# One block for the last layer norm and the experts, with unit 0's GELU between the norm's halves

## The chip, the core and the metric

The kernel runs on one core of a Trainium2 chip. The core has four computing engines, each with its own instruction queue: TensorE (PE, with its weight loads as PEld), VectorE (DVE), ScalarE (ACT) and GpSimd (POOL). SyncE (SP) mostly issues transfers; ScalarE can issue them too. The engines wait for each other through semaphores, and each engine takes its instructions strictly in order. The metric is device time in microseconds of the whole program, the median of several runs.

## The reference, cut to what matters

The program computes, for x of shape 4 x 192 x 32 x 32 (batches, channels, 1024 positions):

- a group norm, a selective scan in four directions, its norm and GELU, added to x;
- a layer norm over the 192 channels, attention with 12 heads and a bias table, projected and added;
- a layer norm over the channels, z, and a mixture of four experts on z, added.

The change concerns the last line alone:

```
m = mean(v); s = var(v); z = (v - m) / sqrt(s + 1e-5)          # over the 192 channels
probs = softmax(z @ gate_w + gate_b)                            # four experts
masked = probs * (one of the two largest); masked /= sum(masked) + 1e-9
h = gelu(z @ w1[e] + b1[e]); y = h @ w2[e] + b2[e]              # 192 -> 768 -> 192, every expert
out = v + sum over e of masked[e] * y[e]
```

All experts are computed for all positions, in float32.

## The kernel before

The program runs as blocks one after the other: preparation, scan, attention's preparation, attention, the last norm (`layer_norm` called by `expert_norm`), and the experts (`experts`). A block ends on all engines before the next one starts.

Channels lie on the partitions, as two halves of 96; a *chunk* is 512 positions of one batch (`CH`), so there are eight chunks, two for each of the four batches.

**The norm (L916 to L1020).** For each chunk GpSimd adds the two channel halves (L1009), TensorE multiplies the sum with a matrix that averages over partitions (L950), VectorE subtracts the mean from both halves (L967, one instruction each), ScalarE squares both (L988), GpSimd adds the squares (L1013), TensorE averages again (L956), ScalarE takes Ln and then Exp with -0.5 (L995, L997), and VectorE multiplies both halves by it (L974). Chunks are interleaved by one step: the mean of chunk i stands ahead of the variance of chunk i - 1. Beside it SyncE loads all weights of the experts (L1806 to L1817), and after the second chunk of a batch it moves z within the on-chip memory to a second layout with 128 channels in `z_head` and the other 64, twice, in `z_tail` (L1821 to L1824). It waits for all of these at the block's end.

**The experts (L1834 to L2030).** A *unit* is one chunk and one expert; there are 32, in the order batch, chunk, expert. First TensorE turns the bias b1 (L1891) and computes the router's logits for all chunks (L1896); VectorE copies them with the router's bias (L1977), TensorE transposes them (L1902), VectorE collects them (L1982) and computes softmax, rank and gates in some 35 small steps (L1986 to L2005), with one Exp on ScalarE (L1951). Then, for each unit:

- `hidden`: six matmuls with the first 128 channels (L1912, the *heads*) and six with the other 64 (L1916, the *tails*) into six PSUM banks `psH`;
- ScalarE takes GELU with the bias from each bank into `hid` (L1962); `hid` has two buffers;
- `outputs`: four groups of six matmuls over the 768 hidden channels into two further banks `psE` (L1924); VectorE multiplies each group by the gate and accumulates (L2024), after it has set the accumulator to the gated b2 for a first expert (L2015, L2018).

After the fourth expert of a chunk TensorE transposes the accumulator back (L1933), VectorE adds the residual (L2028) and SyncE stores. In float32 every matmul shows as two records. What sets TensorE's order is the order of the code: `hidden` of the next unit stands ahead of `outputs` of the present one, but not across a batch's end, since the loop over batches starts with a `hidden` of its own:

```
for b in range(NB):
    hidden(b, 0, 0, b * (2 * EXPERTS), b * 2 + 1)
    for c in range(2):
        for e in range(EXPERTS):
            ...
            outputs(e, n)
        turn_back(b, c, n)
```

The Exp and Ln of the norm and the router need another function table on ScalarE than GELU does; a table load shows as `ACT_TABLE_LOAD`. ScalarE's GELUs stand in a loop over batches, whose body holds one table load.

## Time and profile before

| | us |
|---|---|
| median of 3 runs | 2836.12 (2835.49 to 2838.62) |
| the profiled execution | 2837.92, span 2836.1 |
| TensorE busy | 2257.4 (80% of the span) |
| VectorE busy | 2102.7 (74%) |
| ScalarE busy | 1333.2 (47%) |
| last norm's block, from its first issue to the experts' first matmul | 2249.92 to 2294.57 |
| first outputs of an expert | 2323.4 |

The span is from the first to the last instruction of one execution; the device time is a little longer. Busy shares are means over stages with different limits, so they are read by stage. A line of the timeline gives the start and the length in us of one or several like instructions, the engine, the line of the program, the tile written and the tile read; in brackets stands how long the engine stood idle before and which instruction ended that. PEclk is the granted clock of TensorE as a share of 2.4 GHz; it shows as 1.0 or 0.5, or a mean of both.

### The profile page before, as it was taken

What the parts mean: (1) busy time and instruction counts of PE and PEld (TensorE: products, weight loads), DVE (VectorE), ACT (ScalarE), POOL (GpSimd) and SP (SyncE); (2) the same over time, 40 slices, a digit from 0 to 9 for tenths busy, and PEclk for the clock granted to TensorE, in tenths of its full rate; (3) what the DMA queues carried; (4) which work ended last, traced back from release to release, by engine and by line L of the source; (5) the groups of instructions that cost most, each with busy time, mean ns of one, the idle gap of its engine ahead of it and who ended that gap; (6) DMA issues with size and microseconds to landing.
All of it is one profiled execution on the core that took longest, in us unless ns stands there. A gap on an engine that the chain in (4) does not pass through costs nothing. (4 is left out here: it accounts for less than half of the span.)

```text
span 2836.1 us, 33002 instructions
## 1 busy us (share of the span) xinstructions
PE 2257.4 (80%) x8796; PEld 805.2 (28%) x8796; DVE 2102.7 (74%) x2852; ACT 1333.2 (47%) x1870; POOL 1409.1 (50%) x726
## 2 busy tenths in 40 slices
PE   3666656666675766666688899999999879999999
PEld 1111101111110110111143133232332237667766
DVE  4999999999999999999775887787878542212212
ACT  3454444445444453544564277676767532222221
POOL 3999999999999899999755000000000210000000
PEclk9577777777667676777887799999999879999999
DMA  4444444544454454444436013113213420000000
GB/s 117 170 151 173 163 151 154 182 160 144 170 167 152 148 182 148 153 173 163 141 88 146 1 25 46 25 25 41 31 25 46 92 63 6 6 6 6 6 6 12
DMA packets 101851, 274.03 MB, mean 97 GB/s; under 512 B 17089, under 2 KB 32007, under 8 KB 101639
## 3 DMA queue, kind: packets, MB, share of 16 engines
q1 hardware_dynamic: 97600, 271.89, 33.2%
q8 instruction: 64, 1.05, 0.2%
q10 hardware_dynamic: 4078, 0.19, 0.1%
q14 instruction: 109, 0.89, 0.1%
HBM read 226.55 MB, written 41.22 MB: 94 GB/s over the span
## 5 line engine op out<-in xcount | busy, mean ns | idle before, releaser
L694 POOL TENSOR_TENSOR hs<-hs,c_rep 128x1024 f32<-128x1024 f32 x384 | 897.6, 2355 | 84.0 <-DVE hs L790 53.4
L480 PE MATMUL psU<-b_stack,b_sel 96*128 96x512 bf16 x640 | 309.0, 495 | 458.8 <-DVE hs L790 456.2
L1736 DVE TENSOR_REDUCE mx<-ps 128x1 f32<-128x512 f32 x864 | 539.4, 685 | 101.6 <-PE ps L1575 96.3
L1711 ACT ACTIVATE P<-ps 128x512 f32<-128x512 f32 x768 | 417.7, 599 | 233.0 <-PE ps L1587 208.9
L740 DVE TENSOR_TENSOR psU<-psU,dtu_rep 128x512 f32<-128x512 f32 x640 | 431.4, 679 | 32.2 <-PE psU L480 15.1
L609 ACT ACTIVATE decay<-dt_rep,a_neg 128x1024 f32<-128x1024 f32 x320 | 360.8, 1140 | 165.6 <-DVE hs L790 142.5
L448 PE MATMUL psY<-hs,state_sel 128*32 128x512 f32 x1572 | 424.7, 901 | 5.3 <-ACT du L586 3.6
L790 DVE TENSOR_TENSOR_SCAN hs<-decay,hs,psU 128x512 f32<-128x512 f32 x320 | 408.0, 1275 | 2.3
L790 DVE TENSOR_TENSOR_SCAN hs<-decay,psU 128x512 f32<-128x512 f32 x320 | 388.2, 1213 | 0.0
L1575 PE MATMUL ps<-ks,qs 96*128 96x512 bf16 x864 | 344.2, 402 | 18.4 <-PEq L1563 7.8
L480 PEld LDWEIGHTS psU<-b_stack,b_sel 96*128 96x128 bf16 x640 | 62.8, 100 | 983.4 <-DVE hs L790 879.4
L2024 DVE SCALAR_TENSOR_TENSOR acc<-psE,gate,acc 128x192 f32<-128x192 f32 x128 | 53.5, 418 | 382.5 <-PE psE L1924 379.5
L1587 PE MATMUL ps<-qs,ks 99*128 99x512 bf16 x768 | 293.8, 383 | 0.0
L1962 ACT ACTIVATE hid<-psH,b 128x512 f32<-128x512 f32 x192 | 114.4, 695 | 317.8 <-PE psH L1916 317.8
L1924 PE MATMUL psE<-w,hid 128*128 128x192 f32 x1536 | 257.1, 328 | 0.0
L609 ACT ACTIVATE psU<-dt_rep,a_neg 128x1024 f32<-128x1024 f32 x64 | 71.6, 1118 | 390.5 <-DVE hs L790 390.5
L1924 PEld LDWEIGHTS psE<-w,hid 128*128 128x128 f32 x1536 | 248.8, 190 | 21.2 <-ACT hid L1962 21.2
L1600 PE MATMUL psO<-P,v_now 128*32 128x512 f32 x1536 | 205.4, 607 | 0.0
L1912 PE MATMUL psH<-z_head,w_head 128*128 128x512 f32 x384 | 172.7, 600 | 2.5 <-ACT hid L1962 1.7
L1511 POOL TENSOR_TENSOR nm<-zero,top 128x32 f32<-128x32 f32 x13 | 3.3, 251 | 332.8 <-DVE top L1740 332.8
L1575 PEld LDWEIGHTS ps<-ks,qs 96*128 96x128 bf16 x864 | 83.8, 98 | 297.9 <-DVE mx L1736 235.7
L1519 POOL COPY v_now<-V 128x512 f32 (+1 forms) x15 | 9.0, 610 | 318.7 <-PE psO L1600 318.6
(235 smaller groups left out, 2361.2 us busy)
## 6 DMA issues: line engine op xcount, KB each, us to landing
c_rep<-bc_rows SPq DMA_DIRECT2D x132, 512.0 KB, 4.7
dt_rep<-dt_rows SPq DMA_DIRECT2D x99, 512.0 KB, 4.6
dtu_rep<-dt_rows SPq DMA_DIRECT2D x99, 512.0 KB, 6.3
b_rep<-bc_rows SPq DMA_DIRECT2D x33, 512.0 KB, 6.3
dt_rows<-dt SPq DMA_DIRECT2D x33, 384.0 KB, 3.3
dt_rows<-soft SPq DMA_DIRECT2D x33, 384.0 KB, 3.4
qs<-qk_parts SPq DMA_DIRECT2D x90, 128.0 KB, 6.2
ks<-qk_parts SPq DMA_DIRECT2D x90, 128.0 KB, 6.7
```

The source lines that it names most:

```text
L448: m = pe.matmul(psY[BLK * j:BLK * j + BLK, c, :], s.state_sel[:], hs[:, h_slot(ui, 3 * trip + j), CH * c:CH * c + CH], start=(trip == (fir ...
L480: pe.matmul(psU[:, q % UR, :], s.b_sel[:, r, nq, :], b_stack[:, p, CH * pos:CH * pos + CH], start=True, stop=True).then_inc(b_spread, 1)
L609: nc.scalar.activation(decay_of(t, r), dt_rep[:, rep_slot(ui, j), :].rearrange("p (c l) -> p c l", c=2), ACT.Exp, scale=s.a_neg[:, col:col ...
L694: pool.tensor_tensor(h, h, c_rep[:, nq, :], ALU.mult).then_inc(hc_ready, 1)
L740: v.tensor_tensor(u, u, dtu_rep[:, rep_slot(ui, j), CH * pos:CH * pos + CH], ALU.mult).then_inc(dbu_ready, 1)
L790: v.tensor_tensor_scan(h, da, db, init, ALU.mult, ALU.add).then_inc(scan_done, 1)
L1575: m = pe.matmul(ps1[:, bank, :], qs[0:KQ, hg, head, 128 * qt:128 * qt + 128], ks[0:KQ, hg, head, CH * c:CH * c + CH], start=True, stop=not ...
L1587: m = pe.matmul(ps2[:, bank, :], ks[0:KM, hg, head, 128 * kt:128 * kt + 128], qs[0:KM, hg, head, CH * qc:CH * qc + CH], start=True, stop=n ...
L1600: m = pe.matmul(psO[32 * head:32 * head + 32, :], v_now[:, kt, GH * hg + head, :], P[:, kt % 2, head, :], start=(kt == 0), stop=(kt == KT ...
L1711: nc.scalar.activation(P[:, kt % 2, head, :], ps2[:, bank, :], ACT.Exp).then_inc(exp_done, 1)
L1736: v.reduce_max(mx[:, slot, u:u + 1], ps1[:, (slot * MAXES + u) % R, :], AX.X).then_inc(max_done, 1)
L1924: m = pe.matmul(psE[:, tt % 2, 0:D], hid[:, e % 2, t, 128 * tt:128 * tt + 128], w2[:, e, t, :], start=(t == 0), stop=(t == HT - 1))
```

## The change

The norm and the experts become one block, `ffn`, and `layer_norm`, `expert_norm` and `experts` go.

- ScalarE issues the weights of w1 and of three experts' w2 at the start of the attention, into the memory that held the input x (now declared over 128 partitions). SyncE loads b1, the router's weights, b2 and the last expert's w2 in the merged block.
- z moves to its second layout chunk by chunk, with a semaphore for each. The norm's subtraction, square and scaling take both halves in one instruction.
- TensorE takes the norm's matmuls from the fourth mean and the third variance on between the heads of units 0 and 1; the norm now uses the two banks of `psE`, so that `psH` is free for the hidden layers. The router follows unit 1, and the hidden layer of unit 2 follows the router.
- ScalarE takes the GELUs of unit 0 after the norms of chunks 0 to 3, and those of unit 1 after the norms of chunks 4 to 7.
- The unit loop runs two units ahead throughout, with three `hid` buffers, and the ranking is done in a few wide steps with masks that GpSimd makes.

On TensorE before, at the end of the norm and the start of the experts (`lf_` tiles are the norm's; `w` with `_head` or `_tail` is the expert's first weight, `w` alone the second):

```order
L950 MATMUL lf_ps_mean<-lf_both,average 96x512
L956 MATMUL lf_ps_var<-lf_sq,average 96x512 x2
L942 UNCONDITIONAL_BRANCH
L1883 UNCONDITIONAL_BRANCH
L1891 MATMUL psE<-ident,b_rows 128x24
L1896 MATMUL psH<-Zf,gate_w 32x512 x16
L1902 MATMUL psH<-ident,logit_t 128x128 x8
L1912 MATMUL psH<-z_head,w_head 128x512 x6
L1916 MATMUL psH<-z_tail,w_tail 128x512 x6
L1912 MATMUL psH<-z_head,w_head 128x512 x6
L1916 MATMUL psH<-z_tail,w_tail 128x512 x6
L1924 MATMUL psE<-w,hid 128x192 x24
```

On TensorE now, from the start of the merged block (`norm_work_f` holds what the norm averages, `X` is the memory that now holds the weights):

```order
L1831 MATMUL psE<-norm_work_f,average 96x512
L1887 MATMUL psH<-ident,b_rows 128x24
L1831 MATMUL psE<-norm_work_f,average 96x512
L1837 MATMUL psE<-norm_work_f,average 96x512
L1831 MATMUL psE<-norm_work_f,average 96x512
L1837 MATMUL psE<-norm_work_f,average 96x512
L1854 MATMUL psH<-z_head,X 128x512
L1831 MATMUL psE<-norm_work_f,average 96x512
L1854 MATMUL psH<-z_head,X 128x512
L1837 MATMUL psE<-norm_work_f,average 96x512
L1854 MATMUL psH<-z_head,X 128x512
L1831 MATMUL psE<-norm_work_f,average 96x512
```

The first three means and two variances still stand together, but the fourth mean (the first row with `norm_work_f` after a `z_head` row) and all later ones now stand behind a head of unit 0, and so behind the transfer of the first chunk.

On TensorE now, from the tails of unit 1 on (unit 1's first four heads have one or two norm matmuls behind each, as unit 0's have one):

```order
L1863 MATMUL psH<-z_tail,X 128x512 x6
L1901 MATMUL psE<-Zf,gate_w 32x512 x16
L1907 MATMUL psE<-ident,norm_work_f 128x128 x8
L1854 MATMUL psH<-z_head,X 128x512 x6
L1863 MATMUL psH<-z_tail,X 128x512 x6
L1872 MATMUL psE<-X,hid 128x192 x24
L1854 MATMUL psH<-z_head,X 128x512 x6
L1863 MATMUL psH<-z_tail,X 128x512 x6
```

The tails of unit 1 are followed by the router's 16 matmuls and 8 transposes, the hidden layer of unit 2, the outputs of unit 0, and then hidden layer and outputs in turn.

On ScalarE before, the end of the norm, the router's Exp and the first unit's loop (`lf_sq`, `lf_dev` are the norm's squares and inverse deviations):

```order
L997 ACTIVATE lf_dev<-lf_dev 96x512
L988 ACTIVATE lf_sq<-Zf 96x512 x2
L995 ACTIVATE lf_dev<-lf_ps_var,eps 96x512
L997 ACTIVATE lf_dev<-lf_dev 96x512
L995 ACTIVATE lf_dev<-lf_ps_var,eps 96x512
L997 ACTIVATE lf_dev<-lf_dev 96x512
L942 UNCONDITIONAL_BRANCH
L1948 UNCONDITIONAL_BRANCH
L1951 ACTIVATE pr<-pr 128x128
L1952 UNCONDITIONAL_BRANCH
L1958 ISA
L1961 ISA
```

On ScalarE now, the fourth and later chunks (`norm_work_f` is both, by its slots):

```order
L1937 ACTIVATE norm_work_f<-psE,eps 96x512
L1939 ACTIVATE norm_work_f<-norm_work_f 96x512
L1937 ACTIVATE norm_work_f<-psE,eps 96x512
L1939 ACTIVATE norm_work_f<-norm_work_f 96x512
L1931 ACT_TABLE_LOAD
L1931 ACTIVATE hid<-psH,b 128x512 x6
L1950 ACT_TABLE_LOAD
L1923 ACTIVATE norm_work_f<-Zf 96x1024 x2
L1937 ACTIVATE norm_work_f<-psE,eps 96x512
L1939 ACTIVATE norm_work_f<-norm_work_f 96x512
L1923 ACTIVATE norm_work_f<-Zf 96x1024
L1937 ACTIVATE norm_work_f<-psE,eps 96x512
```

Six GELUs with a table load ahead and one behind now stand between the inverse deviation of chunk 3 and the square of chunk 4.

The diff, cut to its core:

```diff
+W2_HELD = 3
+WEIGHT_DMAS = 3 * EXPERTS + W2_HELD
...
-def layer_norm(nc, s, src, dst, tag, after=None):
...
+                for e in range(EXPERTS):
+                    act.dma_start(s.w1_head[:, e, :], w.w1[e, 0:128, :]).then_inc(s.weights_in, 16)
+                    tail = w.w1[e, 128:D, :].rearrange("p (j o h) -> p j o h", o=2, h=128)
+                    for o in range(2):
+                        act.dma_start(s.w1_tail[TAIL * o:TAIL * o + TAIL, e, :, :], tail[:, :, o, :]).then_inc(s.weights_in, 16)
+                for e in range(W2_HELD):
+                    act.dma_start(s.w2[:, e, :, :], w.w2[e].rearrange("(t p) d -> p t d", p=128)).then_inc(s.weights_in, 16)
                 half_of(0, 0, 0, None)
...
-def expert_norm(nc, w, s):
...
-def experts(nc, w, s):
+def ffn(nc, w, s):
...
+        STEPS = 2 * NB
+        NORMS, HIDS, AHEAD = 4, 3, 2
+        UNITS_F = NB * 2 * EXPERTS
+        TURN = (2, 3, 4, 5, 0, 1)
...
+                sp.dma_start(b1_rows[:], w.b1.rearrange("e (t p) -> (e t) p", p=128)).then_inc(b1_in, 16)
+                for n in range(STEPS):
+                    b, cs = n // 2, slice(CH * (n % 2), CH * (n % 2) + CH)
+                    sp.wait_ge(normed, n + 1)
+                    sp.dma_start(z_head[0:HC, b, cs], Z[:, b, 0, cs]).then_inc(moved[n], 16)
+                    sp.dma_start(z_head[HC:128, b, cs], Z[0:128 - HC, b, 1, cs]).then_inc(moved[n], 16)
+                    for o in range(2):
+                        sp.dma_start(z_tail[TAIL * o:TAIL * o + TAIL, b, cs], Z[128 - HC:HC, b, 1, cs]).then_inc(moved[n], 16)
...
+                    if n == 2:
+                        sp.dma_start(w2_last[:], w.w2[EXPERTS - 1].rearrange("(t p) d -> p t d", p=128)).then_inc(w2_in, 16)
...
+                def add_halves(n):
+                    if n >= NORMS:
+                        pool.wait_ge(normed, n - NORMS + 1)
+                    y = part(s.Y, n)
+                    pool.tensor_tensor(work[:, n % NORMS, 0, :], y[:, 0, :], y[:, 1, :], ALU.add).then_inc(both_ready, 1)
+                def add_squares(n):
+                    pool.wait_ge(squared, n + 1)
+                    q = work[:, n % NORMS, :, :]
+                    pool.tensor_tensor(q[:, 0, :], q[:, 0, :], q[:, 1, :], ALU.add).then_inc(sq_ready, 1)
+                add_halves(0)
+                add_halves(1)
+                pool.memset(gate_w[:], 0.0).then_inc(cleared, 1)
+                pool.memset(gate_b[:], 0.0).then_inc(cleared, 1)
+                for n in range(STEPS):
+                    add_squares(n)
+                    if n + 2 < STEPS:
+                        add_halves(n + 2)
...
-                pe.sem_inc(e_ready, CT + START)
+                pe.sem_inc(e_ready, START)
...
+                def mean(n):
+                    pe.wait_ge(both_ready, n + 1)
+                    if n:
+                        pe.wait_ge(centred, n)
+                    pe.matmul(psE[0:HC, 0, :], s.average[:], work[:, n % NORMS, 0, :], start=True, stop=True).then_inc(mean_ready, 1)
+                def variance(n):
+                    pe.wait_ge(sq_ready, n + 1)
+                    if n:
+                        pe.wait_ge(log_ready, n)
+                    pe.matmul(psE[0:HC, 1, :], s.average[:], work[:, n % NORMS, 0, :], start=True, stop=True).then_inc(var_ready, 1)
+                def norm_piece(i):
+                    if i % 2 == 0 and i // 2 + 3 < STEPS:
+                        mean(i // 2 + 3)
+                    elif i % 2:
+                        variance(i // 2 + 2)
+                def hidden(u):
+                    b, c, e = unit(u)
+                    if e == 0:
+                        pe.wait_ge(moved[2 * b + c], 4 * 16)
+                    for i, t in enumerate(TURN):
+                        pe.wait_ge(h_done, u * HT + i + START)
+                        if t == 0:
+                            pe.wait_ge(summed, 1 + max(0, (u - AHEAD) // EXPERTS))
+                        pe.matmul(psH[:, t, :], s.w1_head[:, e, 128 * t:128 * t + 128],
+                                  z_head[:, b, CH * c:CH * c + CH], start=True, stop=False)
+                        if u == 0 and i < 4:
+                            norm_piece(i)
+                        if u == 1 and i < 4:
+                            norm_piece(4 + 2 * i)
+                            norm_piece(5 + 2 * i)
...
+                mean(0)
+                pe.wait_ge(b1_in, 16)
+                pe.transpose(psH[:, 1, 0:EXPERTS * HT], b1_rows[:], s.ident[0:EXPERTS * HT, 0:EXPERTS * HT]).then_inc(b1_turned, 1)
+                mean(1)
+                variance(0)
+                mean(2)
+                variance(1)
+                pe.wait_ge(s.weights_in, WEIGHT_DMAS * 16)
+                pe.wait_ge(b1_turned, 2)
+                hidden(0)
+                hidden(1)
+                pe.wait_ge(normed, STEPS)
+                pe.wait_ge(gate_in, 5 * 16)
...
                 m.then_inc(logits, 1)
                 pe.wait_ge(logits_taken, 2)
...
                 m.then_inc(logits_turned, 1)
+                pe.wait_ge(w2_in, 16)
+                hidden(2)
                 pe.wait_ge(gates_ready, 1)
...
-                for b in range(NB):
-                    hidden(b, 0, 0, b * (2 * EXPERTS), b * 2 + 1)
-                    for c in range(2):
-                        for e in range(EXPERTS):
-                            n = b * (2 * EXPERTS) + (c * EXPERTS + e)
-                            if e + 1 < EXPERTS:
-                                hidden(b, c, e + 1, n + 1, b * 2 + (c + 1))
-                            elif c == 0:
-                                hidden(b, 1, 0, n + 1, b * 2 + 1)
-                            outputs(e, n)
-                        turn_back(b, c, n)
+                for u in range(UNITS_F):
+                    if 0 < u < UNITS_F - AHEAD:
+                        hidden(u + AHEAD)
+                    outputs(u)
+                    if unit(u)[2] == EXPERTS - 1:
+                        turn_back(u)
...
+                def square(n):
+                    act.wait_ge(centred, n + 1)
+                    nc.scalar.activation(work[:, n % NORMS, :, :], part(Z, n), ACT.Square).then_inc(squared, 1)
+                def evict(u):
+                    e = unit(u)[2]
+                    if u >= HIDS:
+                        act.wait_ge(e_ready, (u - HIDS + 1) * CT + START)
+                    for i, t in enumerate(TURN):
+                        act.wait_ge(h_ready, u * HT + (i + 1))
+                        nc.scalar.activation(hid[:, u % HIDS, t, :], psH[:, t, :], ACT.Gelu,
+                                             bias=b1[:, HT * e + t:HT * e + t + 1]).then_inc(h_done, 1)
+                def invert(n):
+                    act.wait_ge(var_ready, n + 1)
+                    d = work[:, n % NORMS, 1, :]
+                    nc.scalar.activation(d, psE[0:HC, 1, :], ACT.Ln, bias=s.eps5[0:HC, :]).then_inc(log_ready, 1)
+                    act.wait_ge(log_ready, n + 1)
+                    nc.scalar.activation(d, d, ACT.Exp, scale=-0.5).then_inc(dev_ready, 1)
+                nc.scalar.preload_act_table_set("natural_log_exp_and_others")
+                square(0)
+                square(1)
+                for n in range(STEPS // 2):
+                    invert(n)
+                    if n < 2:
+                        square(n + 2)
+                act.wait_ge(b1_turned, 2)
+                evict(0)
+                nc.scalar.preload_act_table_set("natural_log_exp_and_others")
+                square(4)
+                square(5)
+                for n in range(STEPS // 2, STEPS):
+                    invert(n)
+                    if n + 2 < STEPS:
+                        square(n + 2)
+                evict(1)
                 act.wait_ge(own, 2)
+                nc.scalar.preload_act_table_set("natural_log_exp_and_others")
                 nc.scalar.activation(pr[:], pr[:], ACT.Exp).then_inc(exp_ready, 1)
-                with act.Fori(0, NB, 1) as b:
...
+                for u in range(2, UNITS_F):
+                    evict(u)
...
+                def centre(n):
+                    v.wait_ge(mean_ready, n + 1)
+                    v.tensor_tensor(part(Z, n), part(s.Y, n), psE[0:HC, 0, :].unsqueeze(1).broadcast_to([HC, 2, CH]),
+                                    ALU.subtract).then_inc(centred, 1)
+                def scale(n):
+                    v.wait_ge(dev_ready, n + 1)
+                    v.wait_ge(centred, n + 1)
+                    z = part(Z, n)
+                    d = work[:, n % NORMS, 1, :]
+                    v.tensor_tensor(z, z, d.unsqueeze(1).broadcast_to([HC, 2, CH]), ALU.mult).then_inc(normed, 1)
...
+                centre(0)
                 v.wait_ge(b1_turned, 1)
-                v.tensor_copy(b1[:], psE[:, 0, 0:EXPERTS * HT]).then_inc(b1_turned, 1)
+                v.tensor_copy(b1[:], psH[:, 1, 0:EXPERTS * HT]).then_inc(b1_turned, 1)
+                centre(1)
+                for n in range(STEPS):
+                    scale(n)
+                    if n + 2 < STEPS:
+                        centre(n + 2)
...
+                v.wait_ge(masks, 2 + EXPERTS)
+                step(v.tensor_tensor(wins[:], pr[:].unsqueeze(3).broadcast_to([128, TT, EXPERTS, EXPERTS]),
+                                     pr[:].unsqueeze(2).broadcast_to([128, TT, EXPERTS, EXPERTS]), ALU.is_ge))
+                step(v.tensor_tensor(wins[:], wins[:], upper[:].unsqueeze(1).broadcast_to([128, TT, EXPERTS, EXPERTS]), ALU.mult))
...
-        s.X = held_x.enter_context(nc.sbuf_tensor("X", [HC, NB, 2, L], F32))
+        area = held_x.enter_context(nc.sbuf_tensor("X", [128, NB, 2, L], F32))
+        s.X = area[0:HC, :, :, :]
...
+        ffn(nc, w, s)
         held_x.close()
...
-            expert_norm(nc, w, s)
-            experts(nc, w, s)
```

## Rows read from the trace of the kernel before

**Rows 1.** Stage windows: start:end, length, busy (records) by engine, PEclk, DMA share, GB/s

```profile
2249.90:2294.50 44.60, 27.18 (x32) 6.62 (x32) 20.48 (x32) 20.56 (x33) 20.12 (x18) 0.59 0.82 209
```

**Rows 2.** Chain of waits in order of time: start, length, engine, tile, line, count

```profile
2294.84 5.54 PE psH L1896 x32
2300.40 1.42 DVE logit_t L1977 x2
2301.87 1.82 PE psH L1902 x8
...
2304.51 7.59 PE psH L1912 x12
...
2323.48 8.00 PE psE L1924 x48
```

**Rows 3.** Timeline, norm's first chunk: start, length, engine, line, out<-in, count [idle before]

```profile
2250.06 2.48 POOL L1009 TENSOR_TENSOR lf_both<-Y 96x512 f32<-96x512 f32 x2
...
2251.37 2.32 PE L950 MATMUL lf_ps_mean<-lf_both,average 96*96 96x512 f32 x4 [2.46 <-POOL lf_both L1009]
...
2252.50 2.50 DVE L967 TENSOR_TENSOR Zf<-Y,lf_ps_mean 96x512 f32<-96x512 f32 x4 [2.88 <-PE lf_ps_mean L950]
...
2256.37 1.10 PE L956 MATMUL lf_ps_var<-lf_sq,average 96*96 96x512 f32 x2 [2.68 <-POOL lf_sq L1013]
...
2257.50 0.68 ACT L995 ACTIVATE lf_dev<-lf_ps_var,eps 96x512 f32<-96x512 f32 x1 [1.32 <-PE lf_ps_var L956]
```

**Rows 4.** Timeline, three of the eight variance matmuls

```profile
2271.17 2.02 PE L956 MATMUL lf_ps_var<-lf_sq,average 96*96 96x512 f32 x2 [0.40 <-POOL lf_sq L1013]
...
2278.80 2.02 PE L956 MATMUL lf_ps_var<-lf_sq,average 96*96 96x512 f32 x2 [0.39 <-POOL lf_sq L1013]
...
2282.30 2.02 PE L956 MATMUL lf_ps_var<-lf_sq,average 96*96 96x512 f32 x2 [1.48 <-POOL lf_sq L1013]
```

**Rows 5.** Timeline, last chunk's scaling and transfers; then SyncE's wait: total, times, longest

```profile
2285.74 1.29 DVE L974 TENSOR_TENSOR Zf<-Zf,lf_dev 96x512 f32<-96x512 f32 x2 [2.21 <-ACT lf_dev L997]
...
2288.27 1.50 SPq L1824 DMA_DIRECT2D z_tail<-Zf  x2
...
SPq L1827 <- DMA z_tail<-Zf: 3.4, 1, 3.4
```

**Rows 6.** Chain of waits, hidden layers inside the first batch and at its border

```profile
2380.85 5.15 PE psH L1912 x12
2386.00 2.78 PE psH L1916 x12
...
2438.01 5.15 PE psH L1912 x12
...
2454.55 8.00 PE psE L1924 x48
```

**Rows 7.** Timeline of ScalarE around a table load, and the first six GELUs

```profile
1414.37 0.63 ACT L632 ACTIVATE decay<-decay 96x512 f32<-96x512 f32 x1
1415.02 1.28 ACT L646 ACT_TABLE_LOAD   x1
...
2314.55 3.58 ACT L1962 ACTIVATE hid<-psH,b 128x512 f32<-128x512 f32 x6
```

**Rows 8.** Groups by line, wide operations: busy, mean ns | idle before

```profile
L1254 ACT ACTIVATE norm_work<-X 96x1024 f32<-96x1024 f32 x8 | 8.5, 1057 | 13.4 <-DVE X L1315 13.4
...
L1736 DVE TENSOR_REDUCE mx<-ps 128x1 f32<-128x512 f32 x68 | 42.7, 684 | 7.8 <-PE ps L1575 7.6
```

**Rows 9.** Stage window inside the attention's preparation (columns as in rows 1)

```profile
1442.00:1493.00 51.00, 41.92 (x137) 23.10 (x135) 42.82 (x48) 38.00 (x54) 30.28 (x23) 1.00 0.40 109
```

**Rows 10.** Timeline: SyncE's first weight issue, first after them; ScalarE's first Exp of the attention

```profile
2249.92 0.37 SPq L1806 DMA_DIRECT2D w_head<-in_L_ffn_w_dram  x1
...
2261.53 2.04 SPq L1811 DMA_DIRECT2D b_rows<-in_L_ffn_b_dram  x1
...
1591.70 0.60 ACT L1711 ACTIVATE P<-ps 128x512 f32<-128x512 f32 x1 [46.70 <-PE ps L1587]
```

289 lines of the change are left out of this document (86 added, 203 removed).

## The prediction

> **What bounds the kernel now.** I read the stage windows first, then the chain of waits from the last norm to the end, then the timeline of that norm line by line. The reader should see three things. First, the last norm is a stage of its own: from 2249.9 to 2294.5 us TensorE holds 32 matmul records, the granted clock is 0.59 in the mean (half is 1.2 GHz, full 2.4) and the DMA share 0.82 [rows 1]. Second, the chain then runs without overlap: router logits from 2294.84, their copy, their transposes, the hidden layers of the first two units from 2304.51, and the first expert outputs at 2323.48 [rows 2]. Third, from there on the chain is TensorE alone; one unit is 5.15 + 2.78 us of hidden layer and 8.00 us of outputs [rows 2, 6]. So what bounds the last 512.6 us (2323.48 to the span's end, 2836.1) is TensorE's own work, and the change can win only in the 73.56 us between the start of the norm's block at 2249.92, where SP issues its first weights [rows 10], and 2323.48.
>
> **The sum is made as a new length for that stretch.** Let t run from the start of the merged block.
>
> Step A, to the first scaled chunk: POOL's add 1.24 (2.48 for two), mean 1.13 (2251.37 to the subtraction's start at 2252.50), subtraction 1.25 (four halves in 2.50), square 1.06, POOL's add 1.24, variance 1.13 (2256.37 to 2257.50), Ln 0.68, Exp 0.63, scaling 1.29, and 0.4 for the hand-overs: t = 10.1 [rows 3, 5, 7, 8]. The second mean now also stands behind the transfer and transpose of b1; the first subtraction ends only at 3.7 us, so I charge nothing; if b1 lands later than that, the second chunk is late by the difference, and the first is not.
>
> Step B, four transfers bring the chunk to where the hidden layer reads it. Before, with chunks twice as wide, the scaling ended at 2287.03, the last issue at 2289.77, and SP waited 3.4 us more: 6.1 us [rows 5]. That is the upper bound; the bare 3.4 us is the lower. I take 5.1, nearer to the upper, since the issues stay four: t = 15.2. TensorE stands here, and behind this wait on its queue stand the third to fifth norm pieces, so DVE's fourth subtraction waits as well.
>
> Step C, unit 0's hidden layer with four norm matmuls between its heads, up to its first finished tile: 5.15 + 4 x 0.85 + 0.75 = 9.3, t = 24.5. The norm matmuls' operands are ready as they come up, by the same durations.
>
> Step D, what the title names. ScalarE does a table load 1.28, six GELUs 3.58, a table load 1.28, the square of chunk 4 at 1.06, then POOL's add 1.24 and hand-overs 0.2 [rows 3, 7, 8]: 8.6, t = 33.1. TensorE does its tails, one head of unit 1 and one mean, and stands for some 4.9 us before the variance of chunk 4. Nothing covers this wait.
>
> Step E, variances of chunks 4 to 7. Before, two chunks took 7.63 us (2271.17 to 2278.80) and the last one 3.5 [rows 4]. In the new order the last variance waits also for a subtraction, a square and a POOL add that follow the scaling of chunk 5, in turn: 7.6 + 5.0 = 12.6, t = 45.7.
>
> Step F, last variance 0.85, two heads 1.72, tails 2.78: t = 51.0. The last scaling ends at 49.6, covered.
>
> Step G, logits: eight groups of 0.43, 3.4 at the full clock (5.54 before), 0.3, the copy 1.42, transposes 1.0 (1.82 before) [rows 2]: t = 57.2. Unit 1's GELUs go on beside it.
>
> Step H, unit 2's hidden layer 7.93 [rows 6]: t = 65.1.
>
> These use the full clock wherever TensorE counts. It will not be had throughout. At 2304.51 the heads took 7.59 us where they take 5.15 later [rows 2, 6]: a surcharge of 2.44 for work that begins at half clock and goes over to the full one. TensorE begins thus three times here: after the wait of B, after that of D, and after the exchange of G. Three times 2.44 is 7.3: t = 72.4.
>
> Last, the gates. The ranking's 24 small steps become four operations on 512 elements, which I price at 0.68 each as the 512-wide reduction, plus smaller ones; the softmax's Exp now needs its own table load of 1.28. I get about 8.6 us from the logits' copy to the gates instead of 10.0, and then an estimated 2 us for the four steps that fill the accumulator with the bias, narrower than the reduction at 0.68 [rows 8]. Unit 2's hidden layer covers 7.9 of it, and two PSUM banks some 4 us more; TensorE loses about 0.6: **t = 73.0**. Without H as its cover the wait would be nearer 8 us.
>
> After this point the new kernel has less to do than the old: unit 2's hidden layer is done (7.93), and at the three batch borders, where two units' hidden layers took 16.54 us (2438.01 to 2454.55) instead of 15.86, the loop runs two units ahead and the 0.68 goes: 2.0 [rows 6]. The rest is 512.6 - 7.93 - 2.0 = 502.7. New stretch 73.0 + 502.7 = 575.7, old 586.2: **10.5 us less**. The profiled execution took 2837.92 us, its span 2836.1; so 2827.4 for that execution, and from the median of the runs, 2836.12, about **2826 us**.
>
> Costed at nothing: the 15 weight transfers that ScalarE issues at the attention's start. SP issued these weights, with the one for the last expert, in 11.6 us (2249.92 to 2261.53), and ScalarE's first Exp there comes after 46.70 us of standing [rows 10]; that idle time hides the issue, and without it the cost would be the 11.6. Moving the weights wins nothing by itself either, since the scaling ended 25 us after their issue [rows 5, 10]. Wider subtractions, squares and scalings: one instruction for two halves, within 0.1 us each way [rows 3, 8].
>
> **Where the skill speaks against it.** Between an Exp at 1414.37 (0.63 long) and the table load at 1415.02 lie 0.02 us, and the load takes 1.28 [rows 7]. The Trainium skill ("ScalarE: Activation LUTs", What ACT_TABLE_LOAD costs) adds a drain of about 1380 ns to each switch and advises (Rules for kernel authors) doing all of one table set before changing to another, which this change does not do. By that rule three loads on the path (two in D, one ahead of the softmax's Exp) would cost an estimated 4.1 us more, 2830; the trace agrees with the load's length and shows no drain around it.
>
> **Rivals.** (1) The clock stays full: t = 65.1 + 0.6, 2818. For it: in the stage from 1442 to 1493 us, where norm matmuls stand between other matmuls as they will here, the granted clock is 1.00 at a busy share of 0.82 [rows 9]. Against it: 0.59 in the norm alone [rows 1], and the long wait of D.
> (2) The clock stays at half through the two mixed units. Then C costs 8.6 more, the variances in E 1, F 5.4, G 3.3 and H 2.4: 20.7 instead of 7.3, 2839: within what can't be told from no change. For it: from its second variance on the norm's matmuls, nearly back to back, took 2.02 us where the first took 1.10, and never came up again [rows 1, 3, 4]. Against it: six of each ten matmuls here are the hidden layer's, which brought it up at 2304.51. The skill's rule that TensorE should be fed without idle stretches between bursts ("TensorE: Matmul & The Clock Gate", Why this matters for your kernels) points this way.
> (3) Slower: the same, and the half clock goes on into the unit outputs. Place: TensorE from unit 2 on; price: each us of work costs one more, 8 for a unit's outputs; it decides once some 3 us of outputs run so, and 2847 if all of unit 0's do. Against it: hidden layer and outputs back to back hold the full clock without a break [rows 2, 6].
> (4) ScalarE stands for a while at every table switch on the path, three times. The rows leave 0.02 us before the one load and bound the rest of the switch below 0.1 [rows 7], so three cost at most 0.3 and the time is 2826; more could come only where this trace has no such switch, with DVE or TensorE waiting on its result.
> That the overlap doesn't come about at all (the first transfers held up until the whole norm is done) I give nothing: each chunk has its own semaphore.
>
> **How the numbers follow.** Forecast 0.55, its own band 2822 to 2831; (1) 0.14; (2) 0.20; (3) 0.07; (4) 0.04. A measurement here tells 0.2% (5.7 us) from no change. The forecast, (1) and (4) lie below 2830.4: faster 0.73; (2) same 0.20; (3) slower 0.07. The range, 2818 to 2838, leaves out (3), half of (2) and a little of (1).
>
> **What would show it.** The first head of unit 0 near t = 15; a gap in TensorE of about 5 us after one head and one mean of unit 1, ended by POOL's add of squares; two table loads around the first six GELUs; first outputs near t = 73; from there 15.9 us a unit, with no longer one at batch borders; the attention stage as long as before. The forecast is wrong if the granted clock in t = 15 to 60 is near 1.0 or near 0.5, or if the wait for the first chunk's transfers is not 4 to 6 us.

## The result, and the profile after

The changed kernel takes 2826.05 us (median of 6 runs, 2822.91 to 2829.64), the kernel before beside it 2838.70 (6 runs, 2835.49 to 2843.81): 0.9957 of the time, 95% interval 0.9943 to 0.9971, which is 12.2 us less. A second measurement gave 0.9970 [0.9958, 0.9982], 8.5 us less. The forecast was 2826 us, 10.1 less than the median it started from. The profiled execution took 2822.91 us, its span 2821.2.

All times t below run from the block's first row, SP's issue of b1 at 2245.46. From there to the span's end it is 575.7 us; before it was 586.2: 10.5 less, as forecast. Most of it is unit 2's hidden layer (7.9 us), which now stands ahead of the first outputs. These still come 2.4 us earlier in the block (71.2 for 73.6), of which the wait for the gates takes back some 1.3, and the three batch borders give about 1.5.

The stages come first, as windows of the trace (busy us and instructions of each engine, TensorE's granted clock, DMA share, GB/s); they answer [rows 1]:

```profile
core 0: us, PE busy (x) PEld busy (x) DVE busy (x) ACT busy (x) POOL busy (x), PEclk, DMA share, GB/s
2245.40:2261.90 16.50, 7.88 (x12) 2.09 (x12) 7.01 (x6) 6.97 (x8) 9.90 (x10) 0.69 0.12 33
2261.90:2273.60 11.70, 11.70 (x26) 4.74 (x28) 4.87 (x5) 3.57 (x5) 4.74 (x3) 0.85 0.39 112
2273.60:2282.30 8.70, 3.69 (x13) 1.05 (x9) 1.22 (x1) 8.15 (x10) 1.35 (x2) 1.00 0.57 144
2282.30:2295.30 13.00, 9.03 (x17) 3.10 (x17) 5.13 (x5) 5.83 (x8) 6.16 (x6) 0.87 0.28 78
2295.30:2302.50 7.20, 7.20 (x18) 2.51 (x18) 2.30 (x2) 4.21 (x6) 1.27 (x5) 0.76 0.51 141
2302.50:2316.60 14.10, 12.57 (x66) 5.04 (x64) 7.16 (x21) 6.43 (x10) 0.00 (x0) 1.00 0.02 7
```

The six rows are A with B, C, D, E, F, and G with H. Where before TensorE had 32 matmul records in 44.6 us at a clock of 0.59, it now works through C and F without a gap, stands 4.6 us in D, and has the full clock from G on.

The chain of waits of the changed kernel answers [rows 2, 6]:

```profile
2261.88 2.04 PE psH L1854 x2
...
2273.63 1.28 ACT L1931
2274.93 3.58 ACT hid L1931 x6
2278.53 1.28 ACT L1950
...
2280.95 1.27 POOL norm_work_f L1801
2282.27 1.79 PE psE L1837 x2
...
2295.29 1.15 PE psE L1837 x2
2296.43 3.37 PE psH L1854 x4
2299.80 2.78 PE psH L1863 x12
2302.57 3.62 PE psE L1901 x32
...
2439.68 1.08 PE psH L1882 x8
2440.76 5.15 PE psH L1854 x12
2445.91 2.78 PE psH L1863 x12
2448.68 8.00 PE psE L1872 x48
...
2571.33 5.15 PE psH L1854 x12
```

Read from the top: the first head of unit 0, ScalarE's load, six GELUs and load, GpSimd's addition and the variance of chunk 4, the variance of chunk 7, the last two heads (four records) and the tails of unit 1, the logits. After the turning back that ends a batch (2439.68) one unit's hidden layer stands ahead of the outputs, where two stood before. The last row is the same place one batch later.

TensorE's timeline shows two stands on that way, ahead of the last variance and in the logits' exchange, and at its end what is left of the wait for the gates:

```profile
2295.29 1.15 PE L1837 MATMUL psE<-norm_work_f,average 96*96 96x512 f32 x2 [2.75 <-POOL norm_work_f L1801]
2296.22 3.57 PE L1854 MATMUL psH<-z_head,X 128*128 128x512 f32 x4
...
2302.51 3.64 PE L1901 MATMUL psE<-Zf,gate_w 96*32 96x512 f32 x32
2307.68 1.09 PE L1907 MATMUL psE<-ident,norm_work_f 128*128 128x128 f32 x8 [1.53 <-DVE norm_work_f L1995]
2308.61 5.32 PE L1854 MATMUL psH<-z_head,X 128*128 128x512 f32 x12
...
2316.63 4.17 PE L1872 MATMUL psE<-X,hid 128*128 128x192 f32 x24
2321.43 2.22 PE L1872 MATMUL psE<-X,hid 128*128 128x192 f32 x12 [0.64 <-DVE acc L2043]
2323.89 2.22 PE L1872 MATMUL psE<-X,hid 128*128 128x192 f32 x12 [0.24 <-DVE acc L2043]
```

### The profile page after: what moved, and what is told of

Same layout as the page of the kernel before. It is cut to its first block and busy times, and to the rows that moved or that the text cites. A ratio compares the mean times of both kernels' runs of the same rounds, so it can differ in the third digit from the quotient of the medians.

```text
span 2821.2 us, 32741 instructions
## 1 busy us (share of the span) xinstructions
PE 2234.7 (79%) x8796; PEld 799.2 (28%) x8796; DVE 2099.9 (74%) x2817; ACT 1333.8 (47%) x1863; POOL 1412.6 (50%) x732
## 5 line engine op out<-in xcount | busy, mean ns | idle before, releaser
L1872 PE MATMUL psE<-X,hid 128*128 128x192 f32 x1152 | 193.9, 328 | 0.9 <-DVE acc L2043 0.9
L1872 PEld LDWEIGHTS psE<-X,hid 128*128 128x128 f32 x1152 | 186.5, 190 | 18.9 <-ACT hid L1931 16.7
L1854 PE MATMUL psH<-z_head,X 128*128 128x512 f32 x384 | 175.1, 602 | 6.0 <-DMA z_tail<-Zf 5.7
```

What stands on the lines that cost most here:

```text
L1854: pe.matmul(psH[:, t, :], s.w1_head[:, e, 128 * t:128 * t + 128], z_head[:, b, CH * c:CH * c + CH], start=True, stop=False)
L1872: m = pe.matmul(psE[:, tt % 2, 0:D], hid[:, u % HIDS, t, 128 * tt:128 * tt + 128], w2_of(e, t), start=(t == 0), stop=(t == HT - 1))
```

## The experiments

All start from the changed kernel unless it says otherwise. Each t is a row's start less that of the block's first row in the same trace.

| kernel | block starts | first head | last variance | logits | first outputs | block to end | ratio to before |
|---|---|---|---|---|---|---|---|
| before | 2249.92 | | | | 73.6 | 586.2 | |
| changed | 2245.46 | 16.4 | 49.8 | 57.1 | 71.2 | 575.7 | 0.9957 |
| changed, again | 2246.68 | 17.3 | 51.6 | 58.7 | 72.9 | 577.4 | 0.9970 |
| GELU after all norms | 2251.30 | 15.9 | 44.4 | 60.8 | 74.9 | 579.4 | 0.9976 |
| that, logits first | 2247.39 | 17.4 | 45.4 | 50.1 | 73.6 | 578.5 | 0.9968 |
| halves on TensorE | 2247.63 | 19.2 | 57.7 | 64.9 | 79.0 | 583.6 | 0.9981 |
| waits filled | 2244.19 | 17.2 | 48.9 | 56.1 | 70.2 | 574.7 | 0.9963 |
| subtraction first | 2245.61 | 17.9 | 49.2 | 54.7 | 68.9 | 573.5 | 0.9939 |
| short norm, logits first | 2247.91 | 16.9 | 37.7 | 41.5 | 65.1 | 569.9 | 0.9948 |
| weights in the block | 2244.81 | 20.8 | 54.4 | 61.6 | 75.7 | 580.3 | 0.9991 |
| before, weights early | 2251.26 | | | | 73.4 | 586.1 | 1.0001 |
| that short norm, filled | 2253.43 | 17.0 | 39.2 | 43.0 | 63.7 | 568.6 | 0.9940 |
| gates without cover | 2254.22 | 16.0 | 50.7 | 57.9 | 65.1 | 587.1 | 1.0002 |
| means ahead | 2250.63 | 19.5 | 34.2 | 38.2 | 58.9 | 563.8 | 0.9918 |

The block's start lies between 2244.2 and 2254.2, though eleven of the fourteen do the same work ahead of it (the exceptions are the kernel before and the two with moved weights). Most of this spread is there long before the block: ScalarE's first Exp of the attention starts anywhere from 1586.1 to 1595.6, and from it to the block's start pass 656.7 to 659.8 us (658.2 in the kernel before, 659.0 in the changed one). The stretch behind it can be compared to about 2 us (575.7 and 577.4 for the same kernel), the ratios to about 0.0013 each way.

### The changed kernel again

> The changed kernel itself once more, beside the others. The merged block of the first profile began 4.5 us earlier than the norm's block of the kernel before (2245.46 and 2249.92), though nothing ahead of it is changed but the weights' issue. Theory (that is the spread from one execution to the next, which all of these profiles show, 2244 to 2251): the block's start differs from 2245.46 by a us or more, while the stretch from the block's start to the span's end is 575.7 within 0.5, and the ratio to the kernel before lies near 0.996. Rival (the change shortens what is ahead of its block): the start lies at 2245.5 within 0.5 again, and the ratio near 0.9945.

Start 2246.68, 1.2 later; ratio 0.9970 [0.9958, 0.9982]. The stretch is 577.4, not 575.7 within 0.5: it spreads by more than expected. The 4.5 us ahead of the block in the first profile lie within the spread of the starts in the table. The two ratios' intervals overlap, so the two measurements can't be told apart.

### The title's step taken away

```
-  evict(0)                 # ScalarE, between the norms of chunks 3 and 4
-  preload_act_table_set("natural_log_exp_and_others")
   (the norms of chunks 4 to 7)
+  evict(0)
   evict(1)
```

> Only the first unit's GELU is moved: ScalarE takes the norms of all eight chunks first, then the GELUs of units 0 and 1, with one table load between; TensorE takes the remaining norm matmuls between unit 0 and unit 1. Theory of the prediction (the two loads and six GELUs are paid on the norm's chain with nothing beside them, and what they let go ahead is only unit 1's heads): the variance of chunk 4 comes 6.1 us earlier (two loads of 1.28 and six GELUs of 3.58), so the last variance starts near t = 43.7 instead of 49.8; after it var, Ln, Exp, load, first GELU make t = 48, unit 1's heads and tails 8 us more, t = 56 to 58 where the logits begin, against 57.1 measured with the interleaving. So 1 us less to 1.5 more in all, 2825 to 2828: the interleaving is worth about nothing. Rival: the interleaving is what wins, since unit 1's heads and tails lie beside the norm of chunks 4 to 7; then the logits begin 3 us or more later than t = 57.1 and the kernel takes 2830 or more.

The last variance came at 44.4, as the theory had it (43.7), and yet the logits came 3.7 us later than in the changed kernel (2.1 against its repetition). The theory failed. TensorE's timeline says why:

```profile
2295.72 2.02 PE L1837 MATMUL psE<-norm_work_f,average 96*96 96x512 f32 x2 [2.69 <-POOL norm_work_f L1801]
2301.17 8.21 PE L1854 MATMUL psH<-z_head,X 128*128 128x512 f32 x12 [3.43 <-ACT hid L1930]
2309.32 2.85 PE L1860 MATMUL psH<-z_tail,X 64*128 64x512 f32 x12
```

Unit 1's heads wait for the last Exp, a load and a GELU, and then begin at half clock: 8.21 us (granted clock 0.64 from 2301 to 2309) where unit 2's take 5.32. In the block the interleaving is worth 2 to 4 us here: it feeds TensorE during the last four norms. The ratios' intervals overlap, so the whole times alone don't show it.

### Logits ahead of unit 1

```
   hidden(0); remaining norm matmuls
+  logits
-  hidden(1); logits; transposes
+  hidden(1): heads; transposes of the logits; tails
```

> As the kernel with all norms first, and the router's logits stand ahead of unit 1's heads, their transposes behind these heads. Theory (the chain from the last norm to the first outputs is a row of steps that only wait for one another, so what is put beside another step is won in full): the copy of the logits (1.4) and nearly the whole gate chain (9.75 from the transposes) lie beside units 1 and 2, the logits themselves (3.6 at full clock, up to 6.8 at half) run while ScalarE loads its table and takes unit 0's GELUs (4.9): first outputs near t = 67 to 69 instead of 72.0, 3 to 5 us less than the changed kernel, 2821 to 2823. Rival: the gates come late again, since the softmax's Exp stands behind unit 1's GELUs on ScalarE and a table load: then outputs wait 2 us or more for the gates and the gain is under 2 us.

The outputs came at 73.6, not 67 to 69, and the block is 1 to 3 us longer than the changed kernel's instead of 3 to 5 shorter. The logits began later than the sum had them (50.1), after 2.69 us of standing, and took 6.52 us instead of 3.64; and unit 1's heads stood behind them on TensorE's queue, so that all of it lay on the path, where the theory had it beside the load and the GELUs. The rival's wait for the gates was there too, at 1.2 us.

### GpSimd's additions of halves taken away

```
-  POOL: work = y[:, 0] + y[:, 1];  PE: matmul(mean, average, work)
+  PE: matmul(mean, average, y[:, 0], start); matmul(mean, average, y[:, 1], stop)
```

> GpSimd's addition of the two halves goes: TensorE averages both halves in two accumulating matmuls. Theory (the first scaling took 2.21 us because it reads two SBUF operands while GpSimd's addition of halves reads two as well, and one of them stands until the other is done): with no such addition near it, the first scaling takes 1.22 and every GpSimd addition 1.26; the first scaled chunk comes at t = 9.6 to 10.4 instead of 11.8 (1.24 for the first addition and 1.0 for the scaling less, one matmul of 0.4 to 1.0 more). Rival (the 2.21 is the scaling's own, of its first use or of the wide operand): it stays near 2.2 with nothing beside it, and the chunk comes near t = 11. In both the later norm has 8 matmuls of 0.85 to 1.0 more on TensorE, partly in waits; the whole kernel within 3 us of the changed one, either way.

ScalarE's squares of the last four chunks now also wait for the scaling four chunks before, which frees their buffer. In the changed kernel, VectorE's scalings and GpSimd's additions of halves read:

```profile
2251.32 1.22 DVE L1968 TENSOR_TENSOR Zf<-Y,psE 96x1024 f32<-96x1024 f32 x1 [2.08 <-PE psE L1831]
2251.53 1.26 POOL L1796 TENSOR_TENSOR norm_work_f<-Y 96x512 f32<-96x512 f32 x1
...
2254.93 1.26 POOL L1796 TENSOR_TENSOR norm_work_f<-Y 96x512 f32<-96x512 f32 x1
2255.06 2.21 DVE L1976 TENSOR_TENSOR Zf<-Zf,norm_work_f 96x1024 f32<-96x1024 f32 x1 [2.52 <-ACT norm_work_f L1939]
...
2260.76 1.22 DVE L1976 TENSOR_TENSOR Zf<-Zf,norm_work_f 96x1024 f32<-96x1024 f32 x1 [2.36 <-ACT norm_work_f L1939]
2260.79 2.31 POOL L1796 TENSOR_TENSOR norm_work_f<-Y 96x512 f32<-96x512 f32 x1
```

Whichever starts first takes its own time, and the other is over some 1.1 us after the first one ends. A subtraction with an operand in PSUM (2251.32) runs beside GpSimd untouched. In the experiment the eight scalings and GpSimd's eight additions of squares read, as groups (ns, least, median, most):

```profile
L1969 DVE TENSOR_TENSOR Zf<-Zf,norm_work_f x8: 1221/1222/1223, 2261.0 to 2307.8; 96x1024 f32<-96x1024 f32 x8
L1795 POOL TENSOR_TENSOR norm_work_f<-norm_work_f x8: 1252/1263/1267, 2254.8 to 2304.0; 96x512 f32<-96x512 f32 x8
```

The 2.21 is gone, so the theory on the two engines holds. The price did not come as expected: the mean's two matmul pairs ran at half clock (1.97 and 1.91 us), the first chunk was scaled only at 14.6 instead of 9.6 to 10.4, and the block is 6.2 to 7.9 us longer than the changed kernel's two, where 3 were allowed.

### Matmuls in the two waits

```
+  3 x matmul(psH[:, 5, :], ident, w1_head)         # ahead of unit 0
   hidden(0)
...
+  3 x matmul(psE[0:HC, 1, :], average, w1_head)    # ahead of the variance of chunk 4
```

> Three matmuls of 512 columns, whose results nobody reads, stand in the wait for the first transfers and three in the wait for the variance of chunk 4. Theory of the prediction (the hidden layers after these two waits lose some 2.4 us each because TensorE begins them at half clock after standing): the granted clock after the two waits rises, unit 0's heads and norm matmuls take 2 us less (11.75 down to near 9.5), the stage after the second wait 1 to 2 us less, and F (7.2) comes near 5.4: 3 to 6 us less in all, 2820 to 2823. Rival: the stages are set by the norm's chain on ScalarE, VectorE and GpSimd, or the clock does not come up for six matmuls: C, E and F keep their lengths within 0.5 us and the whole time stays within 1.5 us, or is up to 3 us more where the added matmuls overrun the waits.

TensorE's timeline there:

```profile
2261.36 1.13 PE L1857 MATMUL psH<-z_head,X 128*128 128x512 f32 x2 [0.92 <-DMA z_tail<-Zf]
...
2293.11 1.99 PE L1840 MATMUL psE<-norm_work_f,average 96*96 96x512 f32 x2 [2.78 <-POOL norm_work_f L1801]
2294.90 2.63 PE L1857 MATMUL psH<-z_head,X 128*128 128x512 f32 x4
```

The first head (two records) takes 1.13 instead of 2.04; from the first head to ScalarE's table load (2271.36) it is 10.0 us instead of 11.75. So in C the clock cost 1.75 us. E stayed at 13.1 (2279.99 to 2293.11), though the granted clock was 1.00 there, and F at 7.1. Theory and rival are each right in one half: C was TensorE's, E was not. The whole time (0.9963) can't be told from the changed kernel's, where 3 to 6 us less were expected.

### The subtraction ahead of the scaling

```
-  scale(n); centre(n + 2)
+  centre(n + 2); scale(n)
```

> One change on VectorE: the subtraction of chunk n + 2 stands ahead of the scaling of chunk n, not behind it. Theory (the stage E of the four last variances, 13.0 us, is one chain that runs through the in-order engines: scaling of chunk n 1.22, subtraction of n + 2 1.21, square of n + 2 1.06, then Ln and Exp of n + 1 0.67 and 0.63, which stand behind that square on ScalarE; 4.7 us a chunk, as the last scalings stand apart in the kernel with all norms first): with the subtraction taken ahead, three chunks are under way, and by the same durations the last variance comes 9.2 us after that of chunk 4 instead of 13.0; the first scaling comes up to 1 us later. The stretch from the block's start to the first outputs falls from 72.0 to 68 to 70, the kernel to 2822 to 2824. Rival (the stage is set by TensorE at half clock, or by VectorE and GpSimd standing for each other: 1.22 + 2.5 us a chunk): E stays above 12 and the time the same within 1.5 us.

E is 10.8 us (2283.99 to 2294.82), F 5.5; from the block's start to the outputs 68.9, and 69.7 with the gate wait (the 72.0 of the expectation has it too). The chain through the in-order engines is confirmed, but of the 3.8 us expected in E, 2.2 came: VectorE stood until 2288.54 for the mean of chunk 6, which TensorE had behind the variance of chunk 4 and a head at half clock (1.65 and 1.91 us). The other 1.7 came in F: TensorE stood 0.62 us ahead of the last variance instead of 2.75, and the two heads behind it took 1.88 instead of 3.57.

### Short norm, filled wait, means ahead

Three kernels, each made from the one before it; the first is made from the two experiments "logits first" and "subtraction first".

```
+  add_halves(n + 3) instead of (n + 2)                  # GpSimd
+  norm matmuls spread between unit 0's heads and tails
--- filled wait
+  3 x matmul(psE[0:HC, 0, :], average, w1_head)         # ahead of the logits
--- means ahead
-  mean(n + 1); variance(n)
+  variance(n); mean(n + 2)                              # first mean(4) ahead of unit 0
```

> The subtraction ahead of the scaling, GpSimd's addition of halves one chunk further ahead, all norms on ScalarE first and their matmuls spread between unit 0's heads and tails, the logits ahead of unit 1. Theory (the norm's chain sets everything here, and can run at some 3.7 us a chunk, which is one scaling and two GpSimd additions that stand for one another, 1.22 + 2.5): the last variance at t = 33 to 36 instead of 45.4 with the logits first, the logits at 37 to 40 instead of 50.1, and from there 24.5 us to the first outputs as measured there: t = 61 to 65 instead of 72.0, the kernel at 2815 to 2819. Rival (TensorE at half clock sets it: 16 norm matmul pairs of 2.0 us at half, and unit 0's 7.9 at full, 15 at half, in one row): the last variance at t = 42 or later, the gain under 4 us.

The last variance came at 37.7, 2 us late: some chunks took 5 us. Outputs at 65.1, and the whole took 2821.38 us, 2 more than expected. Again the logits took 6.50 us.

> The kernel with the short norm and the logits first, and three matmuls of 512 columns, whose results nobody reads, in TensorE's wait for the last scaling (2.69 us there). Theory (the logits took 6.50 us there and 3.64 in the changed kernel because TensorE stood ahead of them and began at half clock): they take 3.7 to 4.5 us, and all behind them comes 2 to 2.9 us earlier: first outputs at t = 62 to 63 instead of 65.1, the kernel at 2816 to 2819. Rival (the clock does not come back for three matmuls, or the logits' length has another cause, such as the operands just written by VectorE): they stay above 6 us and the time is the same within 1 us.

The logits took 3.64: the theory holds for them. Outputs at 63.7, though, since in this execution the norm ran more of its matmuls at half clock (last variance 39.2).

> The kernel with the filled wait before the logits, with TensorE's order changed within unit 0: each mean stands directly behind the variance two chunks before it and ahead of unit 0's matmuls, not behind them, and the last tails stand behind the last variance with two dead matmuls instead of three. Theory (in that kernel VectorE stood 4.8, 2.5 and 3.7 us before three of its subtractions, for means that TensorE had queued behind unit 0's heads and tails; the chain of the norm still sets the time): the last variance comes at t = 35 to 37 instead of 39.2, the logits follow at 38.5 to 40.5, first outputs at 59 to 61.5 instead of 63.7, and the kernel takes 2 to 4 us less, 2816 to 2818. Rival (VectorE and GpSimd standing for each other, 3.7 us a chunk, or the half clock behind the first transfers take the place of that wait): the last variance stays above 38 and the time is within 1 us of it.

TensorE's timeline of the last kernel:

```profile
2284.86 1.10 PE L1838 MATMUL psE<-norm_work_f,average 96*96 96x512 f32 x2
2285.89 1.13 PE L1864 MATMUL psH<-z_tail,X 64*128 64x512 f32 x4
2286.95 1.96 PE L1900 MATMUL psE<-X,average 96*96 96x512 f32 x4
2288.84 3.64 PE L1906 MATMUL psE<-Zf,gate_w 96*32 96x512 f32 x32
2292.41 5.42 PE L1853 MATMUL psH<-z_head,X 128*128 128x512 f32 x12
```

The last variance came at 34.2, a little earlier than expected; the VectorE waits of 2.5 and 3.7 us fell to 1.1 and 1.0, while the one of 4.8 stayed (4.9). No gap stands from the last variance to unit 1. Outputs at 58.9, 2815.04 us, 0.9918 [0.9903, 0.9933] of the kernel before. In the block it is 4.8 us shorter than the kernel it was made from, and 12 to 14 shorter than the changed one.

### The weights, from both sides

```
-  ACT (attention): dma_start(s.w1_head ...), ...    # 15 transfers
+  SP (merged block): the same, behind b1
```

> The 15 weight transfers go back from ScalarE in the attention to SP at the start of the merged block, behind that of b1. Theory of the prediction (moving the weights wins nothing by itself, but the early first unit needs them): SP issues them in some 11 us, and they land 6 to 8 us after their issue, so the last lands near t = 18 and the first chunk's own transfers, issued from t = 11.8, share the queues with them: unit 0's first head near t = 18 to 20 instead of 16.4, and the whole 2 to 4 us more than the changed kernel, 2828 to 2830. Rival 1: the transfers hide in the wait that is there anyway, first head within 0.5 us of 16.4, no difference. Rival 2: ScalarE's issue at the attention's start costs time there, so that this kernel is faster before the block: the stretch from the attention's first Exp to the block's start is 1 us or more shorter.

The first head came at 20.8, 3.5 to 4.4 us late, and all behind it with it. The ratio (0.9991 [0.9980, 1.0001]) stands 6.0 to 9.6 us above the two of the changed kernel; the block explains 2.9 to 4.6 of it. The rest is open: the profiled execution (2826.80) is among the fastest of its 12 runs (2825.74 to 2838.15). Rival 2 is not decided by its own sign: from the attention's first Exp to the block's start it is 656.7 us here, 659.0 and 658.2 in the changed kernel's two traces, but 656.7 also in the kernel with the GELU after all norms, which has that issue, and 658.2 in the kernel before, which has not. Nor is the kernel here faster as a whole.

> The kernel before, with its own norm and its own experts, and with 15 of its 16 weight transfers issued by ScalarE at the attention's start: that part of the change alone. Theory of the prediction (moving the weights wins nothing by itself, since the last scaling ended 25 us after their issue, and the issue lies in ScalarE's 46.7 us of idle time): the norm's block from its start to the first outputs stays 73.6 us within 0.5, and the whole time that of before within 2 us. Rival: the weights' transfers held up the last chunk's transfers or the norm (DMA share 0.82 in that stage): the stretch becomes 1 to 3 us shorter, and so much of the gain belongs to the moved weights.

1.0001 [0.9992, 1.0010], from the block's start to the outputs 73.4: the theory holds. Moved weights win nothing alone, but the merged block needs them for 3 to 4.6 us of its gain.

### The gates without their cover

```
-  hidden(2); outputs(0)
+  outputs(0); hidden(2)
```

> The changed kernel, and unit 2's hidden layer stands behind unit 0's outputs, not ahead of them. Theory of the prediction (the gate chain, 9.7 us from the transposed logits, has unit 2's hidden layer and two PSUM banks as its cover; without the hidden layer the wait is near 8 us instead of 0.9): after its first two output tiles TensorE stands 7 to 8 us for VectorE, and the kernel takes 6 to 7 us more than the changed one, and up to 2.4 more where the clock falls in that wait. Rival (the gate chain runs mostly beside the outputs anyway, or the work behind it has slack that takes the wait back): the wait is under 4 us, or the time is the same within 2 us.

```profile
2319.28 4.14 PE L1872 MATMUL psE<-X,hid 128*128 128x192 f32 x24 [0.88 <-issue]
2331.06 7.05 PE L1872 MATMUL psE<-X,hid 128*128 128x192 f32 x24 [7.64 <-DVE acc L2044]
```

The wait is 7.64, and the 12 matmuls (24 records) behind it take 7.05 instead of 4.17 at the clock it leaves (0.58 granted from 2331.06 to 2338). Sum: 7.64 - 0.88 + 2.9 = 9.7 more; the stretch grew by 9.7 to 11.4, and the change's whole gain is gone.

## Why the prediction came out, step by step

The forecast stretch was 575.7 and 575.74 was measured, but not because each term was right: misses of up to 2.3 us cancelled. That the sum met to a tenth is luck, as the repetition's 577.4 shows too. The differences, measured less forecast:

- **A, +1.7** (11.8 for 10.1). The step "one instruction for two halves, within 0.1 us each way" failed: alone the scaling takes 1.22, beside GpSimd's addition it took 2.21; and the first variance ran at half clock, 2.02 for 1.13. The Trainium skill ("SBUF — State Buffer", SBUF: two separate sides) says that VectorE and GpSimd share a pair of ports as an exclusive lock, and that a VectorE operation with two SBUF inputs and a GpSimd operation that reads SBUF block each other for a whole instruction. Trace and experiment agree (2.21 and 2.31 beside each other, 1.22 and 1.26 apart). The loss is not the wider scaling's own: in the kernel before, two half scalings beside such additions took 1.56 us (2264.29) and 1.49 (2272.01), and 1.28 elsewhere. What the prediction left out is the wait of the two engines for each other.
- **B, -0.5** (4.6): between the two bounds of [rows 5].
- **C, 0** (11.75 for 9.3 + 2.44), by two errors that cancel: with the wait filled C took 10.0 at the full clock (granted 1.00), so the clock cost 1.75, not 2.44, and the rest is 10.0, not 9.3.
- **D, 0** (8.64 for 8.6; TensorE stood 4.61 for 4.9). Its price was right; that it is a price worth paying was shown only by taking it away.
- **E, -2.0, and F, +1.9**. The surcharge stood in the wrong stage. E (13.0 for 12.6 + 2.44) is the norm's chain, as the filled wait and the moved subtraction show; the half clock came in F, behind 2.75 us of standing ahead of the last variance, where two heads (four records) took 3.57.
- **G, -0.1**.
- **H, -2.3**. The third surcharge failed: TensorE stood only 1.53 us in G's exchange, and the clock stayed 1.00. Nor is H on the chain: from 2306.21 to 2323.89 this runs over VectorE's steps to the gates, so a slower H would first have used up the wait for them.
- **Gates, +0.7** (1.3 for 0.6). TensorE stood 0.64 and 0.24 us, but the first unit's outputs reach from 2316.63 to the next head at 2325.95, 9.3 us where 8.0 is usual, so the two waits cost more than the 0.88 of standing. The size of the cover was right: without it the wait was 7.64, where the prediction had "nearer 8 us". The 0.6 itself was partly luck: the terms beside it (8.6 and 2 against a cover of 7.9 and 4) leave no wait, the surcharge on H would have made the cover longer still, and from the collected logits to the gates it took 9.0 (2309.55 to 2318.55), not 8.6.
- **The rest, +0.6** (2821.2 - 2325.95 = 495.3 for 502.7 - 8.0). Of the 0.68 at each batch's border 0.49 goes (three times 0.2): a batch took 131.06 before (2438.01 to 2569.07) and takes 130.57 now (2440.76 to 2571.33). Before, the outputs of a batch's last two units stood in a row and took 15.81 us, where two take 16.00 now; that is the 0.2.
- **The weights, 0.** ScalarE's first Exp in the attention stands 46.78 us, 46.70 before [rows 10]:

```profile
1586.42 0.60 ACT L1606 ACTIVATE P<-ps 128x512 f32<-128x512 f32 x1 [46.78 <-PE ps L1482]
```

So the mechanism and both hidden costs (weights, gates) held, but the clock was over-priced by some 2.4 us (E, F and H together), while A, the gates and the rest were under-priced by 3.0. Of the signs named, the first head came at 16.4 for 15 and the first outputs at 71.2, their wait behind them, for 73; the gap in D and the attention's length came as said. Rivals (1) and (2) have no support: the clock was neither full (0.69, 0.85, 0.87, 0.76 in four of the first five stages) nor half; (3) falls with (2), as the outputs ran at 1.00. Rival (4) has no support either, nor has the drain of the Trainium skill ("ScalarE: Activation LUTs", What ACT_TABLE_LOAD costs): the chain shows at most 0.02 us on either side of the three loads on the path. Here is the one ahead of the router's Exp, with the way on to the gates and to TensorE:

```profile
2309.90 0.30 DVE pr L2004
2310.22 1.28 ACT L1959
2311.51 0.32 ACT pr L1960
...
2318.26 0.31 DVE gate L2023
...
2320.96 0.08 DVE acc L2043
...
2323.89 2.22 PE psE L1872 x12
```

The Trainium skill advises finishing one table set before the next ("ScalarE: Activation LUTs", Rules for kernel authors). Followed alone, this lost 2 to 4 us in the block here. The best kernel follows it too, with a shortened norm; no run has that norm with the GELU between its halves, so it is not shown that this order made it the best.

## What to carry to other kernels

Where a chain runs round several in-order engines, add up one turn of it with what stands in front on each queue: exchanging two VectorE instructions cut one stage from 13.0 to 10.8 us, and in a later version putting the means first brought the last variance from 39.2 to 34.2. Price the half clock only behind a stand of TensorE that the chain really has, and only where TensorE is what the stage waits for. A total that fits proves no term: compare each stage.

## What the runs showed of the hardware

The first profile seemed to gain 4.5 us ahead of the merged block, where only the weights' issue is altered; the other traces put that start anywhere from 2244.2 to 2254.2. So a stage is best compared from its own first row. And a wait of TensorE can cost twice: in these traces the matmuls behind 1.53 us of standing ran at full clock, the logits behind 2.69 us took 6.50 us for 3.64, and 12 output matmuls (24 records) behind 7.64 us took 7.05 for 4.17.
